# The place of the ranks product and of its reading in the shared stage of an attention and mixture-of-experts kernel

## The diff under test

TensorE's ranks product moves from the start of its step to between the up product of the step and the down product of the step before. VectorE's `slots`, which reads the ranks, moves from the start of the step to behind the gated product and the transposition. The two counts that keep bank 0 apart move by one step: the ranks wait for one more turned tile, and the turn that waits for the reading is that of the next step.

```diff
-                    if n - 3 in COUNT_AT:
-                        pe.wait_ge(s_cntr, COUNT_AT[n - 3] + 1)
+                    if n - 4 in COUNT_AT:
+                        pe.wait_ge(s_cntr, COUNT_AT[n - 4] + 1)
                     nc.tensor.transpose(psum[:, 0, HP:], attn_cur[:, k % 2, :], ident).then_inc(s_to, 1)
...
                 def step(n, k):
-                    if shared and n in COUNT_AT:
-                        ranks(COUNT_AT[n], min(n + 3, NT))
                     if shared and k < count - 2:
                         front(n + 2, k + 2)
                     if shared and k < count - 3:
                         turn(n + 3, k + 3)
                     if k >= 1:
                         at(n - 1, k - 1)
                     up(n, k, expert(n))
+                    if shared and n in COUNT_AT:
+                        ranks(COUNT_AT[n], min(n + 4, NT))
                     if k >= 1:
                         down(n - 1, k - 1, expert(n - 1))
...
                 def step(n, k):
-                    if shared and n in COUNT_AT:
-                        slots(COUNT_AT[n])
                     if shared and k < count - 2:
                         front(n + 2, k + 2, 7)
...
                     gated(n, k)
                     if shared:
                         if k < count - 1:
                             turn(n + 1, k + 1)
+                        if n in COUNT_AT:
+                            slots(COUNT_AT[n])
                         for g, part in CHOOSE.get(n, ()):
                             choose(g, part)
```

## The computation

```python
xt = layernorm(x).reshape(b * s, d)                   # 4096 rows of 512
scores = jax.nn.sigmoid(xt @ gate_w.T)                # 8 experts
top_scores, top_idx = jax.lax.top_k(scores, 2)
top_scores = top_scores / (sum(top_scores) + 1e-20) * 2.5
combine = sum(one_hot(top_idx, 8) * top_scores[..., None], axis=1)
h = einsum('td,edh->eth', xt, w1)
u = einsum('td,edh->eth', xt, w3)
y = einsum('eth,ehd->etd', silu(h) * u, w2)
routed = einsum('etd,te->td', y, combine)
shared = silu(xt @ sw1) * (xt @ sw3) @ sw2            # hidden width 352
out = x + routed + shared
```

## Baseline

| what | value |
| --- | --- |
| time, median of 3 runs | 1513.74 us (1513.59 to 1517.65) |
| span of the profiled execution | 1524.5 us |
| TensorE busy | 1408.5 us (92%) |
| VectorE busy | 894.5 us (59%) |
| ScalarE busy | 508.0 us (33%) |
| GpSimd busy | 451.3 us (30%) |
| chain that ended last: TensorE, VectorE, DMA | 72%, 13%, 6% |

### Its profile

One profiled execution on the slowest core, in us unless ns is written; L12 is line 12 of the kernel. 1 busy time (PEld: TensorE's weight loads), 2 busy tenths in 40 slices (PEclk: granted clock), 3 DMA queues, 4 the chain that ended last, 5 costly groups with the idle time before them and its releaser, 6 DMA issues.

```text
span 1524.5 us, 21932 instructions
## 1 busy us (share of the span) xinstructions
PE 1408.5 (92%) x6059; PEld 702.8 (46%) x6060; DVE 894.5 (59%) x2655; ACT 508.0 (33%) x1042; POOL 451.3 (30%) x431
## 2 busy tenths in 40 slices
PE   6997899999999999899899983799999999999996
PEld 3552223333433333455455542455555555555553
DVE  4898998888788764678687754233333333333331
ACT  4662466666676777112021121011111111111110
POOL 0000000000000000000222242677777777777771
PEclk9997999999999999999999996899999999999998
DMA  7685310310320000566677661244444444444442
GB/s 223 218 240 158 76 39 4 83 38 5 71 55 5 5 5 24 156 185 183 155 177 187 169 98 47 46 70 69 70 69 69 70 69 69 69 70 69 69 69 35
DMA packets 124855, 136.81 MB, mean 90 GB/s; under 512 B 37047, under 2 KB 86591, under 8 KB 124775
## 3 DMA queue, kind: packets, MB, share of 16 engines
q1 hardware_dynamic: 101350, 96.56, 24.5%
q0 software_dynamic: 21520, 37.84, 14.3%
q10 hardware_dynamic: 1904, 1.46, 0.3%
HBM read 87.03 MB, written 48.83 MB: 89 GB/s over the span
## 4 chain that ended last, share of the span: by engine, by line
PE 72%; DVE 13%; DMA 6%; issue 5%; ACT 2%; POOL 1%; SPq 1%; ACTq 0%; DVEq 0%; POOLq 0%
PE psum L1051 27%; PE psum L1062 14%; PE psum L964 9%; PE psum L946 7%; PE psum L928 6%; PE psum L878 3%; DVE arena L1244 3%; DVE psum L1242 2%; PE psum L1034 2%; DMA xq<-xn_rows 2%; DMA xn_rows<-xg 2%; PE psum L949 1%; DVE stats L1125 1%; PE psum L1025 1%; DMA attn_cur<-attn_rows 1%
## 5 line engine op out<-in xcount | busy, mean ns | idle before, releaser
L1051 PE MATMUL psum<-arena,xg_t 128*128 (+2 forms) x1648 | 519.3, 469 | 20.2 <-DVE xg_t L1214 19.9
L1051 PEld LDWEIGHTS psum<-arena,xg_t 128*128 128x128 f32 x1648 | 312.2, 195 | 182.1 <-issue 31.9
L786 ACT ACTIVATE arena<-psum 128x512 f32<-128x512 f32 (+3 forms) x640 | 303.1, 536 | 170.7 <-PE psum L946 84.6
L648 POOL DMA_INDIRECT table<-const,slot_i x64 | 62.3, 973 | 856.4 <-DVE slot_i L1429 750.2
L664 POOL DMA_INDIRECT xq<-xn_rows,quad_rows x284 | 271.4, 956 | 97.1 <-issue 86.5
L1062 PE MATMUL psum<-arena,act_t 128*128 (+3 forms) x618 | 282.5, 593 | 1.2 <-ACT act_t L814 0.7
L1244 DVE TENSOR_REDUCE arena<-psum 128x1 f32<-128x512 f32 x384 | 251.3, 684 | 40.2 <-PE psum L928 39.6
L928 PE MATMUL psum<-arena 96*128 96x512 bf16 (+3 forms) x640 | 217.9, 359 | 18.3 <-DVE arena L1242 9.9
L1325 DVE TENSOR_TENSOR act_sb<-psum,silu 128x352 f32<-128x352 f32 x103 | 54.0, 524 | 279.4 <-ACT silu L836 195.0
L946 PE MATMUL psum<-arena 99*128 99x512 bf16 (+3 forms) x640 | 214.3, 352 | 1.5 <-ACT arena L786 0.4
L836 ACT ACTIVATE silu<-psum 128x352 f32<-128x352 f32 x103 | 47.7, 463 | 462.8 <-PE psum L1051 419.0
(11 more groups left out here) (138 smaller groups left out, 891.7 us busy)
## 6 DMA issues: line engine op xcount, KB each, us to landing
arena<-qk_parts SPq DMA_DIRECT2D x48, 256.0 KB, 6.0
arena<-in_w SPq DMA_DIRECT2D x16, 704.0 KB
arena<-in_x SPq DMA_DIRECT2D x32, 256.0 KB, 4.3
x<-in_x SPq DMA_DIRECT2D x32, 256.0 KB
xn_rows<-xg SPq DMA_DIRECT2D x32, 256.0 KB
xq<-xn_rows SPq DMA_DIRECT2D x128, 64.0 KB
out_rows<-y_sb SPq DMA_DIRECT2D x32, 256.0 KB
qk_parts<-arena SPq DMA_DIRECT2D x16, 384.0 KB, 3.2
```

Source lines behind the costliest of these rows:

```text
L786: nc.scalar.activation(probs[:, at_b % PS, d * P:], psum[:, NA + at_b % NBK, 0:CH - d * P], ACT.Exp, scale=float(HD) ** -0.5).then_inc(s_e, 1)
L1051: i = nc.tensor.matmul(psum[:, bank + k % 2, 0:w], xg_t[:, k % 2, c, :], rhs, start=c == 0, stop=c == DC - 1)
```

## Timing with the edit

Run time went down by 0.71%.

| | before | after |
| --- | --- | --- |
| time, median of 10 runs | 1513.89 us (1507.60 to 1520.02) | 1504.07 us (1497.80 to 1509.63) |
| span of the profiled execution | 1524.5 us | 1503.8 us |
| TensorE busy | 1408.5 us | 1407.7 us |
| VectorE busy | 894.5 us | 894.7 us |

The ratio is 0.9929 (95% interval 0.9906 to 0.9953): 9.8 us faster by the medians. Both engines do the same work; what went away is waiting.

The account below looks back on a forecast made before the run. Shared stage bound by nearly full VectorE and TensorE up to step 26, then by their mutual waits and the quarters' reload. Gain 6.4 - 0.5 = 5.9 us, less 0.7 us, gives 5.2 us: 1508.5 us, range 1503.5 to 1514.

Parts of the forecast that it names:

- Steps 12 and 20: Early counting steps of the shared stage: TensorE idles 0.65 us for the ranks, the later ranks product delays the down product; counted 0.
- TensorE's wait for the fresh selection: Steps 27, 29, 31: the up product moves ahead of this wait, 7.74 us in step 31; up product 31 gains 3.6 us.
- tile 31's transposition comes 2.8 us sooner: Slots moved in step 27 bring tile 29's norm 1.5 us sooner; those of step 29 bring tile 31 a further 1.3 us.
- the moved stores of pairs: With the later ranks, the later store of pairs shifts the transfers, so a stall like the 5.68 us could return earlier.
- The way of tile 31 limits the end: End of shared stage: tile 31's way through memory limits the gain; VectorE waited 5.68 us for its quarters.
- The last slots now stand ahead of the last choice: Step 31 on VectorE: 1.4 us of slots, of which 0.9 us hides the sigmoid wait; 0.5 us lost.
- The deduction of 0.7 us for looser queues: Taken off the 5.9 us sum for looser queues, giving 5.2 us.
- The other side: Shifted transfers bring back a stall in an earlier step and TensorE's clock falls; two such steps give 1517 us; slower: 0.08.

## Review

### Why the prediction was right in direction and too small

**The main cause of the measured outcome.** The gain of 9.8 us (ratio 0.9929, 0.9906 to 0.9953) comes mostly from VectorE's half of the change, in the last steps: the slots (seven small operations that turn the ranks into places for the pairs) moved behind the gated product and the transposition. With that half alone, TensorE's ranks product still standing ahead of the up product, the kernel took 0.9944 of the time before (0.9923 to 0.9965), 8.5 us less. The rest, some 2 us, is within the noise of these two ratios; it fits step 31, where with the new order in that step alone, both halves of it, the kernel took 0.9984 (0.9969 to 0.9999), 2.4 us less. With the new order in steps 27, 29 and 31 alone it took 0.9930 (0.9911 to 0.9948), the whole gain; in steps 12 and 20 alone 1.0006 (0.9989 to 1.0022).

**How moving 1.5 us of slots gains 8.5 us.** Two effects add up at tile 29. First, its norm in step 27 no longer has the 1.5 us of slots ahead of it. Second, the slots are what GpSimd waits for to start a run of 16 small stores of pairs, mostly one each 1.26 us. Before, the run began at 870.2 us and the tile's store was issued into it at 875.2 us; it took 5.24 us until the reload could be issued:

```profile
870.23 0.96 POOL L648 DMA_INDIRECT table<-const,slot_i  x1 [6.02 <-DVE slot_i L1429]
...
875.23 0.32 SPq L485 DMA_DIRECT2D xn_rows<-xg  x1
...
880.47 1.88 SPq L493 DMA_DIRECT2D xq<-xn_rows  x4
```

Now the run begins behind the store (873.81 us), which took 2.03 us, and behind the issue of the reload (875.84 us):

```profile
876.73 0.96 POOL L648 DMA_INDIRECT table<-const,slot_i  x1 [11.34 <-DVE slot_i L1429]
```

All three kernels with slots late and no held stores show 2.02 to 2.04 us and 18.8 to 18.9 us from the transposition of tile 27 to that of tile 29; the four with slots early in step 27 show 4.17 to 5.24 us and 22.8 to 25.6 us. That the run of stores itself does it was shown by holding six of them back into the tile's way, with slots late: the store took 4.28 us, VectorE waited 3.12 us, the stretch grew to 22.1 us and the ratio to 0.9960 (0.9947 to 0.9972), beside 0.9930 for the new order in steps 27, 29 and 31 alone in the same session. That is 3.4 us of time for six held stores. A kernel with the slots early and only the stores of pairs late was not run, so how the 8.5 us divides between the two effects is known only from the traces. The slots moved in step 29 take another 1 to 2 us from the stretch between tiles 29 and 30 (11.7 to 12.0 us with them late, 12.9 to 13.7 us with them early).

**Steps 12 and 20 give nothing.** The prediction counted 0 there, since TensorE idles only 0.65 us there and the moved ranks product delays the down product by about as much. The sum is right within the noise (1.0006, 0.9989 to 1.0022, with those steps alone); that these two small terms cancel was not shown.

**TensorE's wait for the fresh selection (up to 7.74 us), and the up product put ahead of it.** The prediction put this first. It was right in step 31 only. There it gave 3.6 us by the prediction, from the end of the transposition to the start of the up product; the trace shows 24.9 us become 19.4 us, since up product 31 also ran 5.05 us instead of 7.40 us. The granted clock was 0.50 from 920 to 924 us before and 1.00 from 909 to 914 us after; TensorE had stood idle 7.74 us in the one case and 3.29 us in the other. With the new order in step 31 alone the local gain was 4.0 us (20.9 us instead of 24.9 us, the up product at 6.57 us) and the kernel gained 2.4 us (0.2 to 4.7 us); whether all of the local gain is paid out, these intervals do not tell. In steps 27 and 29 the wait is hidden behind VectorE's front, its norm of two tiles ahead: with VectorE's half alone TensorE still waited 1.12 us for the selection in step 27 and 2.21 us in step 29, and the transpositions of tiles 27 and 29 were 18.9 us apart all the same. The ranks product put late in step 29 also seems to have a price: up product 30 took 6.75 to 7.75 us in the three kernels that have it, among them the changed kernel (granted clock 0.50 from 895 to 899 us), and 4.95 us in the five others.

**The step that failed.** "Tile 29 is normalised 1.5 us sooner by the slots moved in step 27, tile 31 a further 1.3 us by those of step 29; so tile 31's transposition comes 2.8 us sooner." This is the term of the sum that was too small: of the 5.2 us that were forecast in all, VectorE's half had these 2.8 us, and it alone gave 8.5 us. The step took a tile's way through memory (norm, store, reload, transposition) as a fixed length that the change would only shift. The way of tile 29 from the start of its norm to its transposition was 14.7 us before and 9.5 us after, since the change also moved the stores of pairs out of it. The first 1.5 us of the sum is right: the norm of tile 29 starts 10.9 us behind the transposition of tile 27 in all four kernels with the slots early in step 27 and 9.3 to 9.4 us in the four others. What follows is not: the norm of tile 31 starts 34.7 to 37.4 us behind the transposition of tile 27 with the slots early, and 29.7 us in all three kernels with the slots late and no held stores, so tile 31 is normalised 4.9 to 7.7 us sooner, not 2.8 us. Holding six stores of pairs into the way of tile 29 gave 2.9 us of that back (32.7 us), as much again as the 2.8 us of the prediction. Transposition to transposition, from tile 27 to tile 31, the pair of traces has 44.6 us instead of 52.8 us; part of those 8.2 us is the one execution of before, where up product 27 began at the lower clock (granted 0.50 from 869 to 873 us). The prediction named the moved stores of pairs, but as a danger, and did not look at which tile they stood beside.

**The way of tile 31 limits the end.** This was right: in all eight kernels VectorE waited for its reload from memory, 3.11 to 5.68 us. The change starts this way earlier; that it shortens it is not shown (14.9 us against 15.4 us; 12.2 to 13.5 us in the six other kernels, of both orders).

**The last slots now stand ahead of the last choice (0.5 us lost).** This was right in size: from the gated product of tile 31 to the last output 13.0 us after, 12.7 us before.

**The deduction of 0.7 us for looser queues** had no row behind it. No run isolates such a loss; the kernel gained more than the 5.9 us of the sum without it.

**The other side, new stalls up to 1517 us.** It did not come: the slowest of ten runs took 1509.63 us. A stall at tile 14 or 15 stands in both traces, 8.15 us and 3.62 us, and with the new order in steps 12 and 20 alone VectorE waited only 1.67 us there, but TensorE waited 5.93 us for an attention tile in the same part of the stage, and the time was that of before. A later product at the lower clock did come, up product 30 with its 7.75 us, in place of up product 29 with its 6.30 us; the gain outweighed it.

### What to carry to other kernels

Before moving a small operation, list what it releases on engines that look idle: here 1.5 us of VectorE arithmetic started 20 us of small stores, and six of these stores put back beside one tile's store cost 3.4 us, more than the arithmetic itself. A long wait on an engine is worth only what stands behind it; find who is last at the next meeting point, and if another engine is busy until then, the wait is free. Do not carry a transfer's latency over from the trace before as a constant when the change moves other transfers across it.

### What the runs showed of the hardware

The store of tile 29 (256 KB) and the landing that its reload waits for took 2.02 to 2.04 us when no run of GpSimd's indirect stores was under way, and 4.17 to 5.24 us within such a run (those of tiles 30 and 31, inside a run in all eight kernels, 4.1 to 6.8 us), though the small stores move next to nothing: they had 1.0% of the DMA engines' time between 860 and 920 us before. The transfer view shows what happens: 40 slices of 0.25 us, the busy share of the DMA engines in tenths and the throughput in GB/s, first before, from 874 us (store issued at 875.23, reload at 880.47), then after, from 873 us (store issued at 873.81, reload at 875.84):

```profile
DMA  0100001079992299621901312112001000009213
GB/s 0 4 0 0 0 0 4 0 303 385 344 189 8 16 41 25 41 25 41 149 1 34 25 42 25 43 20 85 11 0 45 0 0 0 0 0 31 47 41 66
```

```profile
DMA  0000004998692003525454999201000010000100
GB/s 0 0 0 0 0 0 172 385 401 213 164 418 82 0 0 111 152 90 174 115 144 142 315 385 377 99 0 4 0 0 0 0 4 0 0 0 0 4 0 0
```

After, the store and the expert weights behind it pass in one burst. Before, the burst ends at 877 us, and for 3 us more a trickle of mostly under 50 GB/s runs, so the rate that the engines reach in the burst is not what limits it. They are not idle, though: from 877.25 to 878.5 us the packets of the queue of SyncE's transfers took 96% of the 16 engines' time and moved 29 GB/s. For the store and the weights together, 0.43 to 0.44 MB in 237 and 230 packets, that queue's packets took 3.9 us of all engines' time before (70.2% of 875 to 880.5 us) and 1.3 us after (51.7% of 873.5 to 876 us). So it is the packets of the large transfers themselves that stay open longer. What holds them, no run here separates. The Trainium skill, page "DMA: Bandwidth & Descriptors", section "Queues, rings and completion order", says that each engine takes turns between the queues that it has work for, and that the write that raises a semaphore lands only behind all earlier writes of that engine, those of other queues too. That a store is reported later beside small stores of another queue agrees with that (4.17 to 5.24 us against 2.03 us); no run here shows either rule by itself, nor that they account for the packets that stay open.

TensorE's granted clock showed its two levels, 1.2 and 2.4 GHz. The up product took 4.95 to 5.05 us at the full one and 5.5 to 7.75 us where it began at the lower and met the full one on its way (7.44 us with a granted clock of 0.50, then 0.81). In step 27 the same old order met the full clock in one execution (4.95 us, with the new order in step 31 alone) and the lower one in others (6.47 us, with the new order in steps 12 and 20 alone; 7.44 us, before), so that such a term should be read from more than one trace. The idle time ahead does not tell it alone: up product 31 took 6.57 us behind 2.56 us of idleness in one kernel and 5.05 us behind 3.29 us in another. With TensorE's turn put ahead of the ranks product, and up product 27 at the full clock, the kernel gained no measurable time (0.9998).
